# Writing out the last four steps of a fused decoder pipeline in an order of their own

**Profiler page.** One profiled execution on the slowest core, in us unless ns is written; L12 is line 12 of the kernel. 1 busy time (PEld: TensorE's weight loads), 2 busy tenths in 40 slices (PEclk: granted clock), 3 DMA queues, 4 the chain that ended last, 5 costly groups with the idle time before them and its releaser, 6 DMA issues.

```text
span 675.1 us, 15073 instructions
## 1 busy us (share of the span) xinstructions
PE 576.4 (85%) x5237; PEld 439.3 (65%) x5238; DVE 404.2 (60%) x1249; ACT 357.4 (53%) x709; POOL 186.5 (28%) x354
## 2 busy tenths in 40 slices
PE   4999786766899999999999999999778869999940
PEld 2666566544566676667676667666645769999930
DVE  3799883425356665786576767658643624445435
ACT  2565552442765566556656655665342556666613
POOL 3032221002012211222323232323233414444423
PEclk9999996979799999999999999999887879999975
DMA  4599941101232553245325532550045111111132
GB/s 107 151 320 265 212 105 47 46 1 46 47 97 59 121 138 97 58 122 146 96 58 140 147 84 62 146 145 11 2 132 138 36 32 48 47 46 44 47 112 87
DMA packets 30727, 64.93 MB, mean 96 GB/s; under 512 B 5556, under 2 KB 16572, under 8 KB 30668
## 3 DMA queue, kind: packets, MB, share of 16 engines
q1 hardware_dynamic: 28244, 59.61, 34.5%
q0 software_dynamic: 2144, 4.43, 2.4%
q10 hardware_dynamic: 280, 0.11, 0.1%
HBM read 50.36 MB, written 13.78 MB: 95 GB/s over the span
## 4 chain that ended last, share of the span: by engine, by line
PE 58%; DVE 14%; issue 14%; DMA 6%; POOL 5%; ACT 2%; SPq 1%; DVEq 0%; POOLq 0%; ACTq 0%
PE ps L858 10%; PE ps L629 8%; PE ps L643 8%; PE ps L624 7%; PE ps L865 5%; DMA t<-in_x 4%; DVE ctxT L1160 3%; PE ps L749 2%; POOL rstd L446 2%; PE ps L578 2%; PE ps L530 2%; PE ps L558 2%; PE ps L773 1%; PE ps L617 1%; DVE t L1153 1%
## 5 line engine op out<-in xcount | busy, mean ns | idle before, releaser
L446 POOL TENSOR_TENSOR rstd<-vare,minus_half 128x1 f32<-128x1 f32 x80 | 44.1, 551 | 264.0 <-DVE vare L1148 263.1
L629 PE MATMUL ps<-ctxT,t 128*64 128x500 f32 x384 | 100.4, 619 | 0.6 <-ACT qbias L929 0.6
L643 PE MATMUL ps<-ring,PT 125*64 125x128 f32 x1536 | 96.1, 280 | 0.0
L643 PEld LDWEIGHTS ps<-ring,PT 125*64 125x64 f32 x1536 | 86.3, 141 | 2.8 <-issue 0.8
L858 PE MATMUL ps<-ctxT 128*128 128x128 f32 x560 | 71.3, 282 | 0.0
L858 PEld LDWEIGHTS ps<-ctxT 128*128 128x128 f32 x560 | 67.5, 197 | 0.4
L929 ACT ACTIVATE PT<-ps 125x512 f32<-125x512 f32 x64 | 38.2, 597 | 49.4 <-PE ps L624 48.0
L1283 DVE TENSOR_REDUCE small<-ps 128x1 f32<-128x1500 f32 x16 | 27.5, 1720 | 57.5 <-PE ps L629 57.5
L624 PEld LDWEIGHTS ps<-kc,P 128*125 128x125 f32 x384 | 48.1, 197 | 19.9 <-issue 16.1
L624 PE MATMUL ps<-kc,P 128*125 128x128 f32 x384 | 56.9, 295 | 3.4 <-ACT P L984 2.3
L617 PE MATMUL ps<-kc,ring 125*128 125x125 f32 x384 | 52.3, 283 | 7.3 <-DVE PT L1165 3.5
(11 more groups left out here) (235 smaller groups left out, 1095.1 us busy)
## 6 DMA issues: line engine op xcount, KB each, us to landing
ring<-in_ctx SPq DMA_DIRECT2D x16, 1344.0 KB
P<-mask_scaled SPq DMA_DIRECT2D x32, 375.0 KB, 5.3
routed<-zeros SPq DMA_DIRECT2D x4, 1950.0 KB, 13.3
ring<-in_ctx SPq DMA_DIRECT2D x16, 156.0 KB
ctxT<-routed SPq DMA_DIRECT2D x35, 65.0 KB, 1.8
wdown<-in_L_ffn_Wdown SPq DMA_DIRECT2D x4, 512.0 KB, 4.1
ring<-expert_out SPq DMA_DIRECT2D x3, 512.0 KB
t<-in_x SPq DMA_DIRECT2D x28, 28.0 KB
```

Of the source, the lines that this page charges most:

```text
L446: nc.gpsimd.tensor_tensor(rstd[:, v:v + 1], vare[:, v:v + 1], minus_half[:], ALU.pow).then_inc(LN[k]["rs"], 1)
L629: m = nc.tensor.matmul(ps[HALF * b:HALF * (b + 1), third, 0:4 * SP], q[:, HALF * b:HALF * (b + 1)], ctxT[:, t % RINGT, b, 4 * SP * third:4 ...
L643: m = nc.tensor.matmul(acc[HALF * b:HALF * (b + 1), :], PT[0:SP, c, HALF * b:HALF * (b + 1)], ctx_in[t % RING][0:SP, SC * b + c, :], start ...
```

**Starting point.**

- median of 3 runs: 678.04 us (678.02 to 680.94)
- the profiled execution's own time, and its span: 676.99 us, 675.1 us
- busy share of the span: TensorE, VectorE, ScalarE, GpSimd: 85%, 60%, 53%, 28%
- 460 to 482 us (last full step): TensorE busy, granted clock: 19.79 of 22 us, 1.00
- 482 to 502 us (step 16): 15.28 of 20 us, 0.78
- 502 to 520 us (steps 17 and 18): 12.59 of 18 us, 0.69
- 520 to 543 us (steps 18 and 19): 16.94 of 23 us, 0.79 up to 530 and 0.87 after
- 543 to 600 us (expert stage): 54.11 of 57 us, 0.94

**Task.**

```python
x = _layernorm(x + _L0_attn_ref(x, ...))            # 16 heads of 8
x = _layernorm(x + _L0_xattn_ref(x, ctx, ctx, mask)) # over 1500 context rows
x = _layernorm(x + _L0_ffn_ref(x, ...))             # x rounded to fp8, times a weight
x = _layernorm(x + _L1_attn_ref(x, ...))            # q, k, v by small MLPs; masked scores without a softmax; norm
x = _layernorm(x + _L1_xattn_ref(x, ctx, ...))      # over the same context rows
x = _layernorm(x + _L1_ffn_ref(x, ...))

def _L1_ffn_ref(x, wg, bg, Wgate, Wup, Wdown):
    logits = xf @ wg.T + bg
    vals, idx = jax.lax.top_k(logits, 2)
    weights = softmax over the two, 0 elsewhere
    for e in range(8):
        g = xf @ Wgate[e].T
        u = xf @ Wup[e].T
        h = g * jax.nn.sigmoid(g) * u
        out = out + h @ Wdown[e].T * weights[:, e:e + 1]
    return out
```

**Patch.** Steps 16 to 19 leave the loop of steps, and each engine's program gets them written out in one list. The values of tile 13 and the scores and values of tiles 14 and 15 are issued by thirds (four of twelve pieces of the context rows), with other work between. The maximum of the scores is taken for each third (`top`) and then over the three. The values and the output of tile 15 get accumulation banks of their own. The last routing groups hold the tiles 12 and 13, 14, and 15, instead of 12 to 14, and 15, and the scatters of tiles 8 to 15 have other places in GpSimd's program. ScalarE's program follows the same order. The diff, cut to its core:

```diff
-        CHOICES = [(0, 4), (4, 4), (8, 4), (12, 3), (15, 1)]
+        CHOICES = [(0, 4), (4, 4), (8, 4), (12, 2), (14, 1), (15, 1)]
...
-        STEPS = range(-1, T + 4)
+        STEPS = range(-1, T)
...
-                if s in (T, T + 1):
-                    scatter([8 + 2 * (s - T)])
...
-                if s in (T, T + 1):
-                    scatter([9 + 2 * (s - T)])
-                if s == T + 2:
-                    scatter(range(12, 15))
-                if s == T + 3:
-                    scatter([15])
...
+            scatter([8])
...
+            root(5, T15)
+            root(6, T13)
+            pool.wait_ge(CS["x4"], T15 + 1)
+            pool.wait_ge(YS["res"], T14)
+            nc.gpsimd.tensor_tensor(xb2[T15 % 2], X[:, T15, :], rows[:, R_XBV, :], ALU.add).then_inc(YS["xb"], 1)
+            scatter([9, 10, 11])
+            root(6, T14)
+            scatter([12])
+            root(6, T15)
+            scatter([13, 14, 15])
...
-                if s == T + 1:
-                    pe.wait_ge(YS["qT"], 2 * d + 2)
-                    pe.wait_ge(YS["p"], d)
-                    for third in range(3):
-                        scores(YS, q2T, d, third)
...
-                if s == T + 2:
-                    moe(EX)
-                    pe.wait_ge(YS["res"], T)
-                    for n in range(EX + 1, EX + 4):
-                        moe(n)
...
+            def scores_by_third(t, third):
+                for b in range(2):
+                    m = nc.tensor.matmul(ps[HALF * b:HALF * (b + 1), third, 0:4 * SP], q2T[:, HALF * b:HALF * (b + 1)],
+                                         ctxT[:, t % RINGT, b, 4 * SP * third:4 * SP * (third + 1)], start=True, stop=True)
+                m.then_inc(YS["s"] if third == 2 else YS["third"], 1)
+
+            logit(T12)
+            pe.wait_ge(CS["ao"], T14 + 1)
+            pe.wait_ge(qz, QZ * (T15 + 1))
+            nc.tensor.transpose(P_TR[:, 0:128], sent[1][:, T15, 0:C], ident)
+            pe.wait_ge(CS["x4"], T14 + 1)
+            nc.tensor.transpose(P_TR[:, 128:256], X[:, T14, :], ident).then_inc(TR["pe"], 1)
+            pe.wait_ge(TR["act"], T + 2)
+            pe.wait_ge(RS["lb"], T12 + 1)
+            nc.tensor.matmul(P_FY, tr[0][:, XQT, :], wf[:], start=True, stop=True).then_inc(CS["fy"], 1)
+            key_side(T14, tr[0])
+            values_of(YS, T13, 0)
+            pe.wait_ge(CS["x3"], T15 + 1)
+            pe.wait_ge(YS["qT"], 2 * T14 + 2)
+            nc.tensor.transpose(P_X3T, X3, ident).then_inc(CS["xt"], 1)
+            values_of(YS, T13, 1)
+            pe.wait_ge(CS["xT"], T15 + 1)
+            for n in range(3):
+                m = nc.tensor.matmul(P_H[:, 128 * n:128 * (n + 1)], w1[:, n, :], X3T, start=True, stop=True)
+            m.then_inc(CS["h"], 1)
+            values_of(YS, T13, 2)
+            pe.wait_ge(XS["max"], T)
+            pe.wait_ge(YS["p"], T13 + 1)
+            scores_by_third(T14, 0)
...
+            pe.wait_ge(YS["p"], T14 + 1)
+            pe.wait_ge(YS["res"], T13 + 1)
+            probabilities(0, YS, P[1], T14)
+            pe.wait_ge(CS["x4"], T15 + 1)
+            nc.tensor.transpose(P_TR[:, 128:256], X[:, T15, :], ident).then_inc(TR["pe"], 1)
+            probabilities(1, YS, P[1], T14)
+            pe.wait_ge(TR["act"], T + 3)
+            key_side(T15, tr[1])
+            row_turned(T13)
+            probabilities(2, YS, P[1], T14)
+            pe.wait_ge(YS["qT"], 2 * T15 + 2)
+            scores_by_third(T15, 0)
+            logit(T13)
+            scores_by_third(T15, 1)
+            scores_by_third(T15, 2)
+            pe.wait_ge(YS["PTa"], 2 * T14 + 2)
+            for third in range(3):
+                values_of(YS, T14, third)
+            counting(3)
+            pe.wait_ge(YS["on"], T14 + 1)
+            pe.wait_ge(RS["lb"], T13 + 1)
+            nc.tensor.transpose(P_O, on2, ident).then_inc(YS["ot"], 1)
+            pe.wait_ge(YS["p"], T15 + 1)
+            probabilities(0, YS, P[1], T15)
+            pe.wait_ge(YS["oT"], T14 + 1)
+            nc.tensor.matmul(P_OV_LAST, oT2, xwv[:], start=True, stop=True).then_inc(YS["vm"], 1)
+            probabilities(1, YS, P[1], T15)
+            probabilities(2, YS, P[1], T15)
+            values_of(YS, T15, 0)
+            row_turned(T14)
+            values_of(YS, T15, 1)
+            logit(T14)
+            values_of(YS, T15, 2)
+            moe(EX)
+            pe.wait_ge(YS["on"], T15 + 1)
+            pe.wait_ge(RS["lb"], T14 + 1)
+            nc.tensor.transpose(P_O, on2, ident).then_inc(YS["ot"], 1)
+            pe.wait_ge(YS["oT"], T15 + 1)
+            nc.tensor.matmul(P_OV_LAST, oT2, xwv[:], start=True, stop=True).then_inc(YS["vm"], 1)
+            counting(4)
+            for n in range(EX + 1, EX + 4):
+                moe(n)
+            row_turned(T15)
+            moe(EX + 4)
+            logit(T15)
+            for n in range(EX + 5, EX + 8):
+                moe(n)
+            counting(5)
+            for n in range(EX + 8, 3 * EX):
+                moe(n)
...
+            def top(t, third):
+                if third == 2:
+                    dve.wait_ge(YS["s"], t + 1)
+                else:
+                    dve.wait_ge(YS["third"], 2 * (t - T14) + third + 1)
+                nc.vector.tensor_reduce(tops[:, t - T14, third:third + 1], ps[:, third, 0:4 * SP], AX.X, ALU.max).then_inc(YS["top"], 1)
+
...
+            outer(T13)
+            dve.wait_ge(CS["w2m"], T15 + 1)
+            nc.vector.tensor_tensor(v2, P_V, rows[:, R_B2V, :], ALU.add).then_inc(CS["v2"], 1)
+            top(T14, 0)
+            dve.wait_ge(CS["s"], T15 + 1)
+            nc.vector.scalar_tensor_tensor(am[:, 0:HALF], P_S, SCALE_L, kc[:, K_TR:K_TR + HALF], ALU.mult, ALU.mult).then_inc(CS["am"], 1)
+            top(T14, 1)
+            dve.wait_ge(CS["av"], T15 + 1)
+            moments(4, P_AV, T15)
+            spread(4, T15)
+            top(T14, 2)
+            dve.wait_ge(CS["lw"], T15)
+            normal(4, y4, P_AV, T15, CS["ao"])
+            largest(T14)
+            residual(T13)
+            dve.wait_ge(CS["r2"], T15 + 1)
+            moments(5, z5, T15)
+            spread(5, T15)
+            sixth_moments(T13)
+            normal(5, X[:, T15, :], z5, T15, CS["x4"])
+            normal(6, X[:, T13, :], res[:, 2, :], T13, YS["x"])
+            copy_probabilities(YS, T14, (XS["pv"], T))
+            logit(T13)
+            choose(3)
+            for third in range(3):
+                top(T15, third)
+            largest(T15)
+            difference(3)
+            outer(T14)
+            read_number(3)
+            place_rows(3)
+            residual(T14)
+            sixth_moments(T14)
+            copy_probabilities(YS, T15, (XS["pv"], T))
+            normal(6, X[:, T14, :], res[:, 2, :], T14, YS["x"])
+            weigh(3)
+            logit(T14)
+            choose(4)
+            difference(4)
+            outer(T15)
+            residual(T15)
+            sixth_moments(T15)
+            read_number(4)
+            normal(6, X[:, T15, :], res[:, 2, :], T15, YS["x"])
+            place_rows(4)
+            weigh(4)
+            logit(T15)
+            choose(5)
+            difference(5)
+            read_number(5)
+            place_rows(5)
+            weigh(5)
```

More of the change, by code:

```diff
@@ L168, in program @@
         qbias = sb("qbias", [128, U])
+        tops = sb("tops", [128, 2, 3])
         act_nudge = sb("act_nudge", [128, 1])
@@ L218, in program @@
         P_V, P_OV, P_PV2 = bank(3, 0), bank(3, 128), bank(5, 0)
+        P_OV_LAST, P_PV2_LAST = bank(7, 128), bank(0, 0)
         def block_buffer(first, n):
@@ L253, in program @@
         CS = group("c", "fy res x3 xt xT h hg w2m q2 v2 s am av ao lw lb r2 x4 fb")
-        YS = group("x2", "km qT s nb p pt PTa PTd pv rl on ot oT vm xb res x")
+        YS = group("x2", "third top km qT s nb p pt PTa PTd pv rl on ot oT vm xb res x")
         RS = group("r", "zero x2 xt xT lg lb pf dv scattered table")
         RN = 20
-        CHOICES = [(0, 4), (4, 4), (8, 4), (12, 3), (15, 1)]
+        CHOICES = [(0, 4), (4, 4), (8, 4), (12, 2), (14, 1), (15, 1)]
         CLOSES = {first + width - 1: g for g, (first, width) in enumerate(CHOICES)}
+        GAP_DONE = [17 if first + width <= 3 * QT else 16 for first, width in CHOICES]
+        T15, T14, T13, T12 = T - 1, T - 2, T - 3, T - 4
         def choice_of(t):
@@ L491, in fused @@
                     nc.gpsimd.tensor_tensor(xb2[c % 2], X[:, c, :], rows[:, R_XBV, :], ALU.add).then_inc(YS["xb"], 1)
-                if s in (T, T + 1):
-                    scatter([9 + 2 * (s - T)])
-                if s == T + 2:
-                    scatter(range(12, 15))
-                if s == T + 3:
-                    scatter([15])
             for s in STEPS:
                 fused(s)
+            root(3, T15)
+            pool.wait_ge(CS["x3"], T15 + 1)
+            pool.wait_ge(CS["lw"], T15 - 1)
```

(183 more changed lines are left out.)

**After the run.** New time over old: 0.9954, so close to no change.

The changed kernel takes 674.76 us (median of 20 runs, 672.48 to 679.23), the kernel before 678.03 us beside it (20 runs, 675.10 to 683.03). The ratio is 0.9954, 95% interval 0.9938 to 0.9971: 2.0 to 4.2 us faster. The profiled execution took 673.25 us with a span of 671.3 us.

What follows compares the result with a forecast made beforehand. From 482 to 543 us no engine was taken to be full: a chain between engines bounds it, with program-order waits. Slots 3 plus scatters 2.5 made 5.5 us, so 678.0 - 5.5 = 672.5 us, range 668.5 to 676.

Steps and rivals of the forecast that it cites:

- Tile 15's state after the fourth norm: First draining step: with tile 13's value matmuls in thirds and the maximum moved, this state comes 2 to 2.5 us sooner.
- Tile 15's slots: Later draining steps: the new order, less VectorE's three small choices, brings these slots 1.7 to 5 us sooner, 3 net.
- strongest objection: Two 3 us choices precede tile 15's maximum and output on VectorE, TensorE idles at lower clock: 680 us; slower given 0.08.
- The lower clock: Tile 15's 48 value matmuls on TensorE: 4.39 us at the lower clock, where tile 14's took 2.79 at the higher.
- Fewer scatters at the end: End of the drain: two fewer of eight scatters stand there, 2.5 us; the block table then ends about level with them.
- The expert stage: The stage behind the drain, starting after the last scatter and the block table: claimed unchanged.

**Why the range held, and why the gain was smaller than forecast.**

The main cause of the measured outcome: the new order does shorten the drain (the four last steps, from tile 15's first transpose in them to the first block load), by 3.55 us in the profile where it is taken with the old routing groups, and with the new groups the profiled drain is 1.87 us longer than that. The reason is that each added choice is a chain of small VectorE operations standing in program order ahead of something that tile 15 waits for. With both, the drain went from 59.57 to 57.89 us in one pair of profiles and from 59.38 to 58.01 in another. The forecast was 672.5 us in a range of 668.5 to 676, 5.5 us faster; the medians gave 674.76 against 678.03, 3.3 us faster.

That the range held is in part luck. Taken off 678.03 us, the drain's 1.4 to 1.7 us give 676.3 to 676.7 us, just outside it; the rest of the 3.3 us isn't explained by any step of the forecast.

- **Tile 15's state after the fourth norm, forecast 2 to 2.5 us sooner.** The way was right and the size too small: 3.5 us. The row's transpose waited 0.3 us and no longer 2.8 us behind tile 13's 48 value matmuls, and VectorE, with the maximum in thirds, took up tile 15's masked scores 0.05 us after TensorE had them (493.04 to 493.09) where it had taken 1.38 us (497.32 to 498.70).
- **Tile 15's slots, forecast 3 us sooner.** This step failed: 0.3 us. The forecast named the choices as its strongest objection and then let only part of it into the sum. The choice for tiles 12 and 13 took 3.06 us (505.29 to 508.35) ahead of the maximum of tile 15's scores. Without it there, in the kernel with the new order and the old groups, the exponential came 2.63 us sooner (26.72 instead of 29.35 us into the drain). The choice for tile 14, with the logit difference, took 3.05 us (519.99 to 523.04) ahead of tile 15's output, whose values had ended at 520.77. With most of it moved behind the output, the scaling came 2.34 us sooner, the drain fell from 57.89 to 55.28 us, and the kernel took 0.9913 of the time before (0.9880 to 0.9945), where the whole change took 0.9954 (0.9938 to 0.9971).
- **The lower clock, named beside it.** TensorE stood idle for most of 510.3 to 512.6 us: VectorE scaled tile 14's output only behind those maxima (511.61, its values had ended at 509.5), and the exponential followed. The granted clock was 1.00 from 506.70 to 510.27 and 0.50, the lower level, from 512.02 to 515.92. The first third of tile 15's values took 1.98 us, the last 1.09. In the kernel without the choice there TensorE waited 0.51 us at that place, and each third took 1.09 or 1.10 us at a granted clock of 1.00. Over about the stretch from tile 13's logits to those values the mean granted clock was 0.77, against 0.96 in that kernel. So 2.63 us at the exponential became 4.77 us at the end of the values (39.20 against 34.43 us into the drain). The forecast put the 4.39 us of tile 15's values before down to the lower clock and had the new order start them sooner, behind the probabilities. They ran at a mean granted clock of 0.63, between the two levels, and after the change the three thirds still took 4.33 us together, at 0.72: they started 2.9 us sooner in the drain and were no faster. The Trainium skill, "TensorE: Matmul & The Clock Gate", section "What's actually happening", says that the gate goes by how busy the engine has been recently; these traces agree, with those numbers.
- **Fewer scatters at the end, forecast 2.5 us.** Mis-sized. The last scatter was issued 2.1 us sooner in the drain, but the block table, which follows tile 15's slots, was only 0.3 us sooner, and it became what the first load waits for: its last operation ended at 538.43 and the load left at 539.46, 1.03 us later. Before, the table had ended at 540.87, so the same 1.03 us would have let the load go at 541.90 and not at 543.27. The scatters could give at most 1.37 us while the slots stayed where they were. Even with the slots 3 us sooner the table would have let the load go 4.37 us sooner, not 5.5. The forecast saw the table end level with the scatters and did not use it as the cap that it is. With the new groups in the old order the scatters of tiles 12 and 13 left early as well, and the drain was 0.77 us longer.
- **The expert stage, forecast unchanged.** No change was seen, but only roughly: 131.8 us from its first load to the end in the first pair of profiles, 132.1 after and 131.2 before in the second, and 130.5 to 132.7 over the seven profiles of these kernels.

Open: the medians gained 3.3 us (2.0 to 4.2), the drain 1.4 to 1.7 us in the two pairs of profiles. The rest lies outside what the profiles show of the change. In the seven profiles the drain began between 478.8 and 483.7 us, in code that is the same in all of them, and the expert stage varied by 2.2 us, so executions differ there by more than the gap. That this is the whole of the gap was not shown. Nor were the parts of the new order (the thirds, the banks for tile 15, the places of the work between) taken apart: the 3.55 us are theirs together.

**What to carry to other kernels.**

When a drain is written out by hand, small work that is cheap on average must be placed by what stands behind it in its engine's order: a 3 us chain of routing operations just ahead of a maximum or an output cost 2.63 and 2.34 us there, with no other tile to hide it, and more followed where the engine that waited lost its clock. Splitting a group to let its transfers leave earlier pays only up to the next dependent of the same data, here the block table, so the sum is capped at that one before anything is added. And where untouched stages vary by more than the effect, measure the changed stretch between two events in the trace, and change one part at a time.

**What the runs showed of the hardware.**

A choice for one tile costs far more than a third of a choice for three. Its elementwise operations took 0.22 us at 64 elements for each partition (one tile), 0.29 us at 128 and 0.36 us at 192, so one tile's chain with the logit difference took 3.05 us, where three tiles' took 4.22 us (512.41 to 516.63 in the kernel with the old groups). Three separate choices instead of two add work to the engine that is waited for. The Trainium skill, "VectorE: DVE Perf Modes", section "The TRN2 errata — SBUF-src ops pay a fixed extra latency per instruction", says that such operations carry a cost for each instruction that doesn't depend on size; the steps of 0.07 us for each 64 elements on a base of 0.15 us agree with it.
